# First retention of a two-layer tower: GpSimd's spacing additions take 64 columns instead of 128

## What was changed

A constant `SPACER = 64` is added, and the additions ahead of GpSimd's indirect transfers in this stage take the first 64 of the 128 columns. Their number, their place, the semaphores and everything else stay as they were; no instruction moves on any engine. Lines of the kernel below the constant move down by one.

```diff
--- before.py
+++ after.py
@@ -292,6 +292,7 @@
         LOADS = 12
         TABLE = 27
         K_BANK = (0, 1, 0, 0)
+        SPACER = 64
         Q_BANK = (1, 1)
 
         block = ctx.enter_context(nc.Block(no_gpsimd_drain=True))
@@ -329,7 +330,7 @@
                     pool.wait_ge(h_ready, g.n - 1)
                 take_ids(g.after())
                 for b in range(GB):
-                    space_out(spare[:, 1, :], ids_step, g.n * (GB + 1) + (b + 2))
+                    space_out(spare[:, 1, 0:SPACER], ids_step, g.n * (GB + 1) + (b + 2))
                     pool.indirect_dma_start(
                         out=rows[:, p, b, :], out_offset=None, in_=table_d,
                         in_offset=bass.IndirectOffsetOnAxis(ap=cur_ids[:, p * GB + b:p * GB + b + 1], axis=0),
@@ -345,7 +346,7 @@
                     if i == 0:
                         pool.wait_ge(placed, g.n + 1)
                     if not is_tail(g):
-                        space_out(spare[:, 0, :], pool_step, g.n * (2 * GB) + (i + 2))
+                        space_out(spare[:, 0, 0:SPACER], pool_step, g.n * (2 * GB) + (i + 2))
                     elif i == 0:
                         pool.sem_inc(pool_step)
                     pool.indirect_dma_start(
```

## The program it belongs to

```python
h = tok(x, conv_w)                       # three table rows per token (k = 3), shifted and added
h = h + retention0(layernorm(h), ...)    # 8 heads, rotary q and k, group norm on k, decay mask
h = h + experts(layernorm(h), ...)       # 8 experts, best 2 of each token, weighted
h = h + retention1(layernorm(h), ...)    # complex retention, gated
h = h + merged_ffn(layernorm(h), ...)    # weights merged per sequence from 8 task vectors
return h
```

## Where the time went without the edit

| what | us |
|---|---|
| median of 3 runs | 2165.67 |
| lowest and highest of the runs | 2161.25, 2166.80 |
| time of the profiled execution | 2164.16 |
| its span in the trace | 2162.5 |
| busy in the span: PE, VectorE, ScalarE, GpSimd | 1967.4, 1518.3, 1340.5, 1237.1 |

### Profiler output for the unedited kernel

One profiled execution on the slowest core, in us unless ns is written; L12 is line 12 of the kernel. 1 busy time (PEld: TensorE's weight loads), 2 busy tenths in 40 slices (PEclk: granted clock), 3 DMA queues, 4 the chain that ended last, 5 costly groups with the idle time before them and its releaser, 6 DMA issues. The chain is left out here.

```text
span 2162.5 us, 58024 instructions
## 1 busy us (share of the span) xinstructions
PE 1967.4 (91%) x19420; PEld 1467.1 (68%) x19420; DVE 1518.3 (70%) x4435; ACT 1340.5 (62%) x2844; POOL 1237.1 (57%) x1544
## 2 busy tenths in 40 slices
PE   5888888888888699999999969999999699999997
PEld 2555555455555477777777737777777599999997
DVE  4978888888887323333333369999998688888877
ACT  3756566666665222222222249999999599899985
POOL 5488888888886678878887821121112033333334
PEclk9999999999998699999999979999999899999999
DMA  3112121221210455555555523111110011111111
GB/s 100 40 58 68 56 67 57 67 63 61 66 57 32 129 161 162 159 160 165 162 162 161 163 68 131 40 39 39 40 47 11 15 36 41 41 41 41 41 41 35
DMA packets 113820, 168.89 MB, mean 78 GB/s; under 512 B 19234, under 2 KB 66747, under 8 KB 113572
## 3 DMA queue, kind: packets, MB, share of 16 engines
q1 hardware_dynamic: 87940, 105.22, 17.2%
q0 software_dynamic: 25760, 62.09, 8.9%
HBM read 121.92 MB, written 45.32 MB: 77 GB/s over the span
## 5 line engine op out<-in xcount | busy, mean ns | idle before, releaser
L1273 ACT ACTIVATE b_hT<-b_hbank,b_w 128x512 f32<-128x512 f32 (+1 forms) x156 | 98.3, 630 | 322.7 <-PE b_hbank L1243 274.5
L351 POOL DMA_INDIRECT sent<-a_xn_mid,a_pos_cur x256 | 265.9, 1039 | 47.3 <-issue 43.5
L1217 POOL DMA_INDIRECT done<-b_y,b_row x270 | 264.2, 979 | 49.5 <-issue 45.9
L1299 DVE TENSOR_SCALAR b_hT<-b_hbank,b_w 128x512 f32<-128x512 f32 (+1 forms) x156 | 105.7, 678 | 234.4 <-PE b_hbank L1243 218.6
L1253 PE MATMUL b_bank<-b_w,b_hT 128*128 128x128 f32 x2160 | 255.9, 276 | 0.7 <-DVE b_hT L1299 0.7
L1253 PEld LDWEIGHTS b_bank<-b_w,b_hT 128*128 128x128 f32 x2160 | 249.2, 193 | 0.9 <-DVE b_hT L1299 0.9
L1243 PE MATMUL b_hbank<-b_xT,b_w 128*128 128x512 f32 (+1 forms) x624 | 248.5, 541 | 0.8 <-ACT b_xT L1280 0.8
L1491 POOL TENSOR_TENSOR c_k_early<-c_xn,const_k_decay 64x512 f32<-64x512 f32 x32 | 40.7, 1273 | 332.7 <-ACT c_xn L1699 332.7
L359 POOL TENSOR_TENSOR tv<-tv 128x128 f32<-128x128 f32 x368 | 176.0, 478 | 58.7 <-DVE a_pos_cur L900 47.8
L1243 PEld LDWEIGHTS b_hbank<-b_xT,b_w 128*128 128x128 f32 x624 | 114.1, 193 | 88.1 <-issue 83.7
L1216 POOL TENSOR_TENSOR b_spacer<-b_fill 128x192 f32<-128x192 f32 x266 | 138.2, 520 | 53.6 <-DVE b_y L1307 41.4
(11 more groups left out here) (247 smaller groups left out, 4580.9 us busy)
## 6 DMA issues: line engine op xcount, KB each, us to landing
b_w<-pack_dram SPq DMA_DIRECT2D x78, 258.0 KB
b_w<-pack_dram SPq DMA_DIRECT2D x78, 256.0 KB
c_rows<-done SPq DMA_DIRECT2D x32, 512.0 KB, 3.9
b_x<-sent SPq DMA_DIRECT2D x57, 260.0 KB
d_b_all<-b_rows SPq DMA_DIRECT2D x32, 256.0 KB, 3.4
out_dram<-h_all SPq DMA_DIRECT2D x32, 256.0 KB, 2.3
b_b<-pack_dram SPq DMA_DIRECT2D x78, 64.5 KB
tv<-tv_dram SPq DMA_DIRECT2D x1, 4736.0 KB, 16.3
```

The lines of the kernel that those rows point to most:

```text
L351: pool.indirect_dma_start(out=sent_d, out_offset=bass.IndirectOffsetOnAxis(ap=pos_cur[:, g.par, b, k:k + 1], axis=0), in_=xn_mid[:, g.par, ...
L1217: pool.indirect_dma_start(out=done_d, out_offset=bass.IndirectOffsetOnAxis(ap=row[:, s.k, j:j + 1], axis=0), in_=y[:, s.par, j, :], in_off ...
```

## On the chip

Change in run time: -1.2%.

| | before | changed |
|---|---|---|
| median, us | 2166.24 (4 runs, 2161.25 to 2167.66) | 2141.22 (4 runs, 2135.34 to 2145.83) |
| span of the profiled execution | 2162.5 | 2141.9 |
| steps 3 to 28 of the first stage | 549.8 | 529.5 |

The ratio is 0.9882, with a 95% interval from 0.9856 to 0.9907: 25 us faster. The forecast was 2139.3 us, 24.9 us under the profiled execution. The profiled execution of the changed kernel took 2143.6 us, 20.6 us less than that of the kernel before. The number held; part of the way to it did not, as the profile shows.

What follows compares the result with a forecast made beforehand. GpSimd was taken as the bound in most steps, a two-step loop through it in the rest. Shorter additions (22.9 us) plus TensorE's clock (2 us) took 24.9 us off 2164.16, giving 2139.3 us, range 2131 to 2156.

Steps and rivals of the forecast that it cites:

- The bound: First stage, steps 3 to 28: GpSimd bounds most steps, a loop leading through it the rest; 21.15 us a step.
- GpSimd's circle: GpSimd's own round of eight scatters and four gathers, 12 additions a step; about 20.6 us without a stop, 19.3 after.
- the loop of two steps: Gather landing, TensorE to positions, scatter, next gathers: 42.50 us over two steps, holding 12 additions.
- forecast 19.4: VectorE alone, in a step of the first stage that nobody stops, was put at 19.36 us.
- The price of one addition: GpSimd's addition ahead of a transfer: 64 columns fewer save 0.11 us, from 411 ns to about 0.30 us.
- What is on the path: Of 27 rounds of eight scatters and four gathers, 17 count: 17 x 12 x 0.11 = 22.4 us saved.
- The clock: Token matmuls after TensorE's waits: shorter waits avoid slow starts costing about 1.0 us each; 2 us gained, between none and 7.
- The sum: Whole kernel: 22.9 us from shorter additions plus 2 us from TensorE's clock, 24.9 us off 2164.16, giving 2139.3 us.
- The loop of two steps takes over everywhere: Rival: the gather-to-gather loop sets every step at 20.6 us, slow clock kept; 14 us gained, 2150 us; chance 0.20.
- More than the path: Rival: every slow matmul start goes and steps even out at 20.0 us; 30 us gained, 2134 us; chance 0.10.
- the 20.0 that I had taken as the floor: First-stage steps cannot fall under about 20.0 us, so the gain cannot exceed 30 us.
- Collisions: Rival: more GpSimd additions are held by VectorE's two-SBUF-input product, 1.03 us each; slower, 2171 us; chance 0.06.

Runs made afterwards that it cites:

- Run 3: Kernel before with these additions widened to 192 columns: 2191.56 us, ratio 1.0114 to the kernel before.
- run 7: Changed kernel (64 columns) with the gather issued one group earlier, ahead of the scatter: 2114.19 us, ratio 0.9783 to the kernel before.
- run 6: Changed kernel with 64-column additions only at the head of each gather and scatter, 2 instead of 12 a step: 2097.39 us, ratio 0.9703 to the kernel before.
- run 4: Changed kernel plus two discarded TensorE matmuls in every second step, where it waits for the gather: 2121.75 us, ratio 0.9794 to the kernel before.
- run 5: Kernel before (128 columns) plus two discarded TensorE matmuls in every second step: 2157.50 against 2163.88 us, ratio 0.9978.
- Run 10: Changed kernel with all these additions at 16 columns: 2122.59 us, ratio 0.9805 to the kernel before.
- run 9: Changed kernel measured once more, with a second profile: 2139.77 us, ratio 0.989 to the kernel before.

## Afterwards

### Why the prediction was right, and where it was not

1. **The bound.** Right: GpSimd's circle, and the loop of two steps beside it. Run 3 shows the first alone, run 7 what remains without the second, run 6 the floor of 18.9 us that VectorE sets (forecast 19.4).
2. **The price of one addition,** 0.11 us: measured 0.108. The rows of two widths were the right source. The Trainium skill (GPSIMD Engine Reference, Elementwise side by side) gives 2.6 cycles an element, 0.139 us as an estimate; this case's rows do not agree, from 192 down to 16 columns: 519 (of the second stage), 411, 303 and 226 ns, 1.6 to 1.7 ns a column.
3. **What is on the path,** 17 turns, 22.4 us. Somewhat too small: at the full clock it is 27 us (steps 21 to 28 of runs 4 and 5, times 26). The count kept every duration as it was, and costed a change of the transfers at nothing. But transfers are held by VectorE as additions are. All 26 transfers over 1.15 us in the stretch of the kernel before, and all 12 in that of the changed kernel, start while VectorE works on a product with two inputs in SBUF (L794, L818, L772), and last until 0.85 to 0.88 us behind its end. The 94 and 91 that start beside its masking product (L741 before), of which one input lies in PSUM, are not stretched. The scatters of the changed kernel meet no such product in the stretch:

```profile
L352 POOL DMA_INDIRECT sent<-a_xn_mid,a_pos_cur x209: 987/989/1011, 90.2 to 619.8; - x105
```

   In steps 21 to 28 of run 5 seven scatters are stretched, by 0.3 to 0.5 us each; in run 4 none is. There GpSimd's busy time falls by 1.78 us a step, 12 x 0.108 = 1.30 from the additions and most of the rest from these transfers, and 1.04 of it shows in the step, since the loop of two steps then takes over.
4. **The clock,** a gain of 2 us. Wrong in sign, and the step that failed: "the long wait would shrink to about 2.2 us", and then the clock would hold. The waits did shrink, to 1.9 to 2.0 us, but in 10 pairs the clock fell nonetheless. In the kernel before, waits of 3.4 to 3.5 us were followed by either level; in the changed one waits of 1.9 to 2.0 us were. The length of the wait does not decide it here; what does was not found. The price of a slow start was mis-sized as well, 1.0 us against 1.69. The clock cost 7 to 13 us more than before (runs 4 and 5).
5. **The sum.** 24.9 forecast, about 4 more from item 3, about 9 less from item 4 (7 lost, by settled steps, where 2 were hoped for): 20 us, as the stretch of the profiled execution shows (20.3). The medians differ by 25 us. Two errors of opposite sign made the number good, which is luck.
6. **The rivals.** "The loop of two steps takes over everywhere" is what happened: 13 waits for the positions in 26 steps, every second step. Its price was 20.6 us a step with the slow clock, measured 20.4. "More than the path" is what run 4 shows once the clock holds, 39.2 / 2 = 19.6 us a step, under the 20.0 that I had taken as the floor. With the price of a slow start as measured, and the one stretched transfer that went, my own sum gives it: (42.50 - 1.69 - 1.30 - 0.43) / 2 = 19.5. "Collisions" did not make it slower, but they were drawn anew, as that rival had it: the stretched transfers moved from the scatters, on the path, to gathers ahead of a wait. Run 10 shows them at work where the additions get shorter still.

The best version measured is run 6, 2097.39 us: 10 of 12 additions left out, 67 us under the kernel before. Its pace is set by VectorE and its waits for ScalarE, so more has to come from there.

### What to carry to other kernels

A change that shortens an engine's work by a known amount moves the rhythm of the others too: price the nominal saving from rows, then say what the waits of TensorE will look like, since a clock that falls in every second step can take back a quarter of the gain or more. Count the circles in a pipelined loop with the steps that each spans and the saving that each holds; narrow the one, and the next takes over. Look at the spread of durations and not at the median alone: what is held by another engine moves with the rhythm, and can move on or off the path. If a filler operation on a bound engine can go, leave it out before making it smaller.

### What was not expected of the hardware

- The token matmuls after a wait of 1.9 to 2.0 us ran at a granted clock of 1.00 in some steps and at 0.53 in others of the same execution (run 9). In the first profile their time crept from 3.7 down to 2.9 us from one pair to the next, while the pairs stayed at 40.8 to 40.9 us; two matmuls without use in the place of the wait kept it at 1.98 (run 4). The Trainium skill (TensorE: Matmul & The Clock Gate, HAM oscillation) describes a loop in which every wait for a transfer leaves the next matmuls at the lower clock. The trace agrees that it can happen round after round, as from step 15 of run 9, and shows in steps 7 to 14 that it need not.
- An addition of 16 columns, 0.226 us by itself, took 1.21 us beside a VectorE product with two SBUF inputs (run 10). The Trainium skill (SBUF — State Buffer, Who interferes with whom) has this as an exclusive hold of the shared port; the rows agree.
- An indirect transfer that GpSimd starts while such a product is under way is held as well: 1.42 us instead of 0.99 in the rows of the loop above. One that starts within 0.04 us of the product's start is not (0.99 us at 538.71 in the kernel before, where the product took 0.76 us instead of 0.69). That whichever comes first holds the other is my reading of these rows; no run sets the order.
- Indirect transfers on GpSimd without anything between them follow at 0.30 us and 1.27 us from start to start in the loop as well (run 6), with a median of 970 ns.
